# Attention and FFT feed-forward layer on 16,384 rows: the feed-forward matrix made among the products of groups 0 and 1, two more PSUM banks and a written-out order for the last batch's second stage, and z spread over 128 rows

## Chip, cores and metric

One core of a Trainium2 chip. The metric is the device time of one launch in microseconds (us), median of the runs; lower is better.

## What is computed

x has 8 batches of 2048 rows of 512 numbers, in float32. Cut to what matters:

```python
def attn(x):                      # 16 heads of 32
    q = elu(x @ Wq.T + bq) + 1;  k = elu(x @ Wk.T + bk) + 1;  v = x @ Wv.T + bv
    kv = einsum('nshd,nshm->nhmd', k, v)              # sum over the 2048 rows of a batch
    z = 1 / einsum('nlhd,nhd->nlh', q, k.sum(1) + 1e-6)
    hs = einsum('nlhd,nhmd,nlh->nlhm', q, kv, z).reshape(b, s, h) @ Wd.T + bd + x
    return layernorm(hs) * gamma + beta
def ffn(x):                       # w is a given complex 512 x 512 matrix
    return real(ifft(fft(x) @ w)) + bias
x = x + layernorm(attn(layernorm(x)))
x = x + layernorm(ffn(layernorm(x)))
```

The FFT, the product with w and the inverse FFT are linear, so the kernel makes one real 512 x 512 matrix M of them (`w_m`), once, and `ffn` is then one product with M.

## The kernel before

Rows are cut into 128 tiles of 128 rows (n or m), four tiles to a group, 16 tiles (four groups) to a batch. The first stage of a tile normalises x (`x1f`), turns it (`transpose_x1`), makes q and k (`project_q`, `project_k`) and adds k'x to four PSUM banks (`outer_kx`). When a batch is complete, its 512 x 512 sum is folded with Wv and Wd into `kvw`. The second stage of a tile takes q, scaled by z, times `kvw` (`attention`), adds x and normalises twice (DVE and POOL: `residual`, `stats_h`, `centre_h`, `affine_h`, `stats_u`, `normalise_u`, `add_x`), turns the result (`transpose_x3`), multiplies by M (`ffn`) and finishes (`square_y` on ACT, `scale_y` on POOL, `finish` on DVE), after which SP stores the tile. Each product of large operands is made of three matmuls (high times high, high times low, low times high: `split_product`, L1081 to L1083), so `attention` and `ffn` are 12 matmuls of 512 columns each.

The program is a software pipeline of 38 steps, written out by hand for each engine. Step t does the first stage of group t and the second stage of group s = t - 4. `step_boundary` is for s that starts a batch, `step_inner` for the other three. Steps 0 to 3 have a first stage alone, steps 32 to 37 a second stage alone. All engines run their own queue in program order and meet at counting semaphores.

- z: `denominators` (PE) makes the sums for a group, ACT copies them (`copy_den`), PE turns them (`turn_denominators`), DVE inverts (`invert`, L698), PE turns them back (`turn_back`, L1170), ACT and DVE split the result into `z_all`, and PE spreads it over 128 columns each (`spread_z`, L1178) for DVE to multiply q with (`q_scaled`). `z_all` and `spread` have 64 rows.
- In `step_inner` DVE stands in this order: `stats_1(m + 4)` (L642, on a tile of x that SP has just asked for), `invert(s)`, `moments_1(m + 4)`, `q_feature(m)`, `z_low(s)`.
- PSUM: banks 0 to 3 for k'x, 4 and 5 for q and k, 6 (`hy_ps`) for `attention` and `ffn` in turn, 7 (`t_ps`) for all turned tiles. `attention(n)` waits until `finish(n - 3)` has read bank 6, `ffn(n)` until `residual(n + 2)` has.
- The opening, ahead of step 0: PE makes M from the given matrices in float32 (`banks[n]` L1222, `m_product` L1235; float32 matmuls appear as two records each, 96 records in all), DVE folds, subtracts and splits (L809 to L851), and step 0 waits for M as a whole:

```python
            pe.wait_ge(m_lo_ok, C)
            pe.wait_ge(wsplit_lo, 1)
```

Of the kernel before, what the change touches and what calls it, by code (L numbers as in the profile page):

```python
# [5 lines left out]
P = 128  # L6
# [19 lines left out]
LAST = D - 1  # L26

# [11 lines left out]
def group_ok(s):  # L39
    return 0 <= s < NG  # L40
# [11 lines left out]
def build(nc, x, wq, wk, wv, wd, rows, bd, gamma, beta, wr, wi, fbias, dft, dft_mid, consts, spread_f, out):  # L52
    with ExitStack() as ctx:
# [6 lines left out]
        def sems(name, n):  # L60
# [31 lines left out]
        xb = sb("xb", [P, 3, D])  # L92
        h = sb("h", [P, 2, D])
        x2 = sb("x2", [P, 3, D])
        x3 = sb("x3", [P, D])
# [20 lines left out]
        wr_sb, wi_sb = x1f[:, 0:4, :], kx_T  # L116
        cosm, sinm, w_cos, w_sin, wq_sb = (q_T[:, j] for j in range(5))
        wk_sb = kx_T
        s_T = w_vT
        row_bc = xb  # L120
        fb, mid, spread_sb = x2[:, 0, :], x2[:, 1, :], x2[:, 2, :]
# [5 lines left out]
        hy_ps = banks[6]  # L127
        t_ps = banks[7]

        ksum_ps, zrow_b, kv_bank, den_b = banks[3], banks[3], banks[2], banks[1]  # L130
        kvw_ps = [banks[0], banks[2], banks[3], banks[1]]


        wr_in, wi_in, cos_in, sin_in, cst_in, row_in, wq_in, wk_in, wv_in, bc_in = (
            sem(n) for n in "wr_in wi_in cos_in sin_in cst_in row_in wq_in wk_in wv_in bc_in".split())
        folded, wsub, wsplit_hi, wsplit_lo, m1_ps, st_ok, m2_ps, mc_ok, m_hi_ok, m_lo_ok, su_dve, setup_dve, setup_pool = (
            sem(n) for n in ("folded wsub wsplit_hi wsplit_lo m1_ps st_ok m2_ps mc_ok m_hi_ok m_lo_ok su_dve "
                             "setup_dve setup_pool").split())
# [26 lines left out]
        def _(sp):  # L165
# [5 lines left out]
            def load_xb(n):  # L171
                if tile_ok(n):
                    wait(sp, x2_ok, n - 2)
                    sp.dma_start(xb[:, n % 3, :], x[n * P:(n + 1) * P, :]).then_inc(xb_in[n % 3], 16)
# [11 lines left out]
            sp.dma_start(wr_sb, chunked(wr)).then_inc(wr_in, 16)  # L186
            sp.dma_start(cosm, chunked(dft[0])).then_inc(cos_in, 16)
            sp.dma_start(wi_sb[:], chunked(wi)).then_inc(wi_in, 16)
            sp.dma_start(sinm, chunked(dft[1])).then_inc(sin_in, 16)
            sp.dma_start(wq_sb, chunked(wq)).then_inc(wq_in, 16)  # L190
            for n in range(3):
                sp.dma_start(row_bc[:, n, :], rows[n].partition_broadcast(P)).then_inc(row_in, 16)
# [1205 lines left out]
```

## Time and profile before

| | |
|---|---|
| median of 3 runs | 2344.48 us (2343.74 to 2347.44) |
| profiled execution: its own time, its span | 2343.88 us, 2342.1 us |
| busy share of the span: PE, DVE, ACT, POOL | 93%, 67%, 43%, 40% |
| start of step 0, of step 2, of step 32 (PE) | 65.5 us, 138.4 us, 2061.5 us |
| DMA, mean over the span | 52 GB/s |

Every step starts with `project_q(0, t)` on PE, so its first matmul of `bank<-x_T,w_qT` tells the steps apart; step 32, which has none, is told by `attention(110)`. A busy PE is not a PE at its peak: its records overlap, and count of matmuls over time says more. The column PEclk is the granted TensorE clock as a share of 2.4 GHz (0.50 is 1.2 GHz). Names in the profile drop the numbers of buffers: `bank` is any PSUM bank, `x_T` is `x1_T` or `x3_T`, `x` is `x2` or `x3`.

### The profile page before, as it was taken

What the parts mean: (1) busy time and instruction counts of PE and PEld (TensorE: products, weight loads), DVE (VectorE), ACT (ScalarE), POOL (GpSimd) and SP (SyncE); (2) the same over time, 40 slices, a digit from 0 to 9 for tenths busy, and PEclk for the clock granted to TensorE, in tenths of its full rate; (3) what the DMA queues carried; (4) which work ended last, traced back from release to release, by engine and by line L of the source; (5) the groups of instructions that cost most, each with busy time, mean ns of one, the idle gap of its engine ahead of it and who ended that gap; (6) DMA issues with size and microseconds to landing.
All of it is one profiled execution on the core that took longest, in us unless ns stands there. A gap on an engine that the chain in (4) does not pass through costs nothing.

```text
span 2342.1 us, 29217 instructions
## 1 busy us (share of the span) xinstructions
PE 2189.3 (93%) x9824; PEld 1673.6 (71%) x9824; DVE 1572.4 (67%) x2775; ACT 996.9 (43%) x1783; POOL 944.0 (40%) x1799
## 2 busy tenths in 40 slices
PE   7899999999999999999999999999999999976665
PEld 3677677777777777777777777777778777754444
DVE  5443677777767777777777777777677777665554
ACT  2454444444444444444444444444444444322111
POOL 1222344444444444434444444434444444423332
PEclk9999999999999999999999999999999999997888
DMA  4101111121112111121111111111111111111110
GB/s 176 52 30 50 32 55 50 37 64 55 55 45 72 41 50 41 50 64 55 46 54 58 53 46 44 54 59 50 54 55 46 61 38 54 37 37 36 36 36 32
DMA packets 65123, 120.72 MB, mean 52 GB/s; under 512 B 6928, under 2 KB 7056, under 8 KB 64976
## 3 DMA queue, kind: packets, MB, share of 16 engines
q1 hardware_dynamic: 64976, 118.86, 15.8%
q8 instruction: 80, 1.31, 0.2%
q14 instruction: 67, 0.55, 0.1%
HBM read 85.28 MB, written 33.55 MB: 51 GB/s over the span
## 4 chain that ended last, share of the span: by engine, by line
PE 63%; DVE 18%; POOL 7%; issue 5%; DMA 4%; ACT 3%; SPq 0%; ACTq 0%; POOLq 0%; DVEq 0%
PE bank L1081 18%; PE bank L1083 17%; PE bank L1082 17%; DMA xa<-x_dram 3%; PE bank L1178 2%; DVE x L782 2%; DVE h L757 2%; PE bank L1093 2%; POOL veh L260 1%; DVE h L730 1%; PE bank L1201 1%; DVE bnh L737 1%; PE bank L1151 1%; DVE bnx L787 1%; DVE x_T L798 1%
## 5 line engine op out<-in xcount | busy, mean ns | idle before, releaser
L1081 PE MATMUL bank<-kvw,q_hl 128*128 128x512 f32 x512 | 224.2, 438 | 39.6 <-DVE x L804 33.4
L301 POOL TENSOR_TENSOR x_hl<-x1f,x_hl 128x512 fp32r<-128x512 f32 x128 | 165.4, 1292 | 212.8 <-ACT x_hl L393 212.8
L308 POOL TENSOR_TENSOR q_hl<-q_T,q_hl 128x512 fp32r<-128x512 f32 x128 | 165.9, 1297 | 178.7 <-ACT q_hl L393 178.7
L1081 PE MATMUL bank<-w_m,x_T 128*128 128x512 f32 x512 | 211.6, 413 | 27.7 <-DVE x_T L798 27.7
L1081 PE MATMUL bank<-x_T,w_qT 128*128 128x512 f32 x512 | 214.3, 419 | 5.5 <-DVE w_m L851 4.0
L1082 PE MATMUL bank<-kvw,q_hl 128*128 128x512 f32 x512 | 212.8, 416 | 0.0
L1083 PE MATMUL bank<-kvw,q_hl 128*128 128x512 f32 x512 | 212.7, 415 | 0.0
L1081 PE MATMUL bank<-w_kT,x_T 128*128 128x512 f32 x512 | 208.3, 407 | 1.6 <-DVE q_T L662 1.6
L1081 PE MATMUL bank<-k_hl,x_hl 128*128 128x512 f32 x512 | 208.6, 408 | 1.0 <-DVE k_hl L674 1.0
L1083 PE MATMUL bank<-w_m,x_T 128*128 128x512 f32 x512 | 204.2, 399 | 0.0
L1082 PE MATMUL bank<-w_m,x_T 128*128 128x512 f32 x512 | 203.6, 398 | 0.0
L1082 PE MATMUL bank<-x_T,w_qT 128*128 128x512 f32 x512 | 201.5, 394 | 0.0
L1083 PE MATMUL bank<-x_T,w_qT 128*128 128x512 f32 x512 | 201.2, 393 | 0.0
L1083 PE MATMUL bank<-w_kT,x_T 128*128 128x512 f32 x512 | 200.8, 392 | 0.0
L1083 PE MATMUL bank<-k_hl,x_hl 128*128 128x512 f32 x512 | 200.6, 392 | 0.0
L1082 PE MATMUL bank<-w_kT,x_T 128*128 128x512 f32 x512 | 199.7, 390 | 0.0
L1082 PE MATMUL bank<-k_hl,x_hl 128*128 128x512 f32 x512 | 199.4, 389 | 0.0
L730 DVE SCALAR_TENSOR_TENSOR h<-xb,r,bank 128x512 f32<-128x512 f32 x128 | 95.4, 746 | 141.2 <-PE bank L1083 141.2
L393 ACT ACTIVATE x_T<-bank 128x512 fp32r<-128x512 f32 x256 | 149.8, 585 | 83.2 <-PE bank L1201 76.3
L414 ACT ACTIVATE e_q<-bank 128x512 f32<-128x512 f32 x128 | 76.4, 597 | 253.6 <-PE bank L1083 249.6
L492 ACT ACTIVATE junk<-bank 128x512 bf16<-128x512 f32 x128 | 75.5, 590 | 234.9 <-PE bank L1083 234.9
L757 DVE SCALAR_TENSOR_TENSOR h<-h,rsh,beta_bc 128x512 f32<-128x512 f32 x128 | 120.6, 942 | 80.5 <-POOL rsh L262 80.4
(129 smaller groups left out, 4993.9 us busy)
## 6 DMA issues: line engine op xcount, KB each, us to landing
xa<-x_dram SPq DMA_DIRECT2D x128, 256.0 KB, 2.8
xb<-x_dram SPq DMA_DIRECT2D x128, 256.0 KB, 2.6
out_dram<-x SPq DMA_DIRECT2D x128, 256.0 KB, 2.1
w_d<-wd_dram SPq DMA_DIRECT2D x32, 256.0 KB, 2.9
q_T<-dft_dram SPq DMA_DIRECT2D x2, 1024.0 KB, 9.7
x1f<-wr_dram SPq DMA_DIRECT2D x1, 1024.0 KB, 5.3
kx_T<-wi_dram SPq DMA_DIRECT2D x1, 1024.0 KB, 9.8
q_T<-wq_dram SPq DMA_DIRECT2D x1, 1024.0 KB, 13.9
```

The lines of the kernel that those rows point to most:

```text
L301: pool.tensor_tensor(x1_hl[:, m % 2, 1, :], x1f[:, m % 5, :], x1_hl[:, m % 2, 0, :], ALU.subtract).then_inc(x1lo_ok, 1)
L308: pool.tensor_tensor(q_hl[:, n % 2, 1, :, :], q_T[:, s % 5, :, i * P:(i + 1) * P], q_hl[:, n % 2, 0, :, :], ALU.subtract).then_inc(qlo_ok, 1)
L393: return act.activation(dst, src, ACT.Copy)
L414: act.activation(e_q[:], mm_ps[m % 2][:], ACT.Relu, scale=-1.0).then_inc(rq_ok, 1)
L492: act.activation(junk[:], hy_ps[:], ACT.Square, accum_out=ssq[:, n % 2:n % 2 + 1]).then_inc(ysq_ok, 1)
L730: dve.scalar_tensor_tensor(out=h[:, j, :], in0=xb[:, n % 3, :], scalar=r1[:, n:n + 1], in1=hy_ps[:], op0=ALU.mult, op1=ALU.add).then_inc(h ...
L757: dve.scalar_tensor_tensor(out=h[:, j, :], in0=h[:, j, :], scalar=rsh[:, j:j + 1], in1=beta_bc[:], op0=ALU.mult, op1=ALU.add).then_inc(a_o ...
L782: dve.tensor_tensor(x2[:, n % 3, :], xb[:, n % 3, :], h[:, n % 2, :], ALU.add).then_inc(x2_ok, 1)
L1081: pe.matmul(dst, left_hi, right_hi, start=start, stop=False, **kw)
L1082: pe.matmul(dst, left_hi, right_lo, start=False, stop=False, **kw)
L1083: return pe.matmul(dst, left_lo, right_hi, start=False, stop=stop, **kw)
L1093: mm = pe.transpose(t_ps[:, j * P:(j + 1) * P], x1f[:, m % 5, j * P:(j + 1) * P], ident)
```

## The change

1. **Opening.** The first stage starts as soon as x and Wq are there. The four float32 products of M's first half (`dft_product`) and the four of its second (`m_product`) stand at the end of step 0 and between the products of step 1, all in bank 6; DVE's, ACT's and POOL's work for M is written between that of the first two groups. SP's loads are in another order. Buffers of the second stage (`late`), `kx_T`, `q_T` and `den_sb` hold the matrices until then.
2. **Inner and boundary steps.** On DVE `invert(s)` and `q_feature(m)` stand ahead of `stats_1(m + 4)`; in boundary steps `q_feature` and `copy_kx` do. Three more small exchanges on ACT, POOL and SP.
3. **Last batch.** From tile 112 on `attention` uses banks 4 and 5 in turn and `ffn` banks 6 and 0, so `attention(n)` waits for `residual(n - 2)` and `ffn(n)` for `finish(n - 2)`. The z items of groups 29 to 31 use banks 1, 2 and 3. From step 33 on DVE, ACT and POOL follow a written-out list, PE a `step_tail`.
4. **z** is spread from 128 rows, those beyond the 32 used ones being zero.

```diff
-                    wait(pe, fin_ok, n - 2)
+                    if n < 3:
+                        wait(pe, h_ok, n)
+                    elif n < TAIL:
+                        pe.wait_ge(fin_ok, n - 2)
+                    elif n < TAIL + 2:
+                        pe.wait_ge(k_ok, NT + n - TAIL - 1)
+                    else:
+                        pe.wait_ge(h_ok, n - 1)
...
-                    pe.wait_ge(h_ok, min(n + 3, NT))
+                    if n < TAIL:
+                        pe.wait_ge(h_ok, min(n + 3, TAIL))
+                    elif n == TAIL + 1:
+                        pe.wait_ge(kvf_ok, C * NB)
+                    else:
+                        pe.wait_ge(fin_ok, n - (n > TAIL))
...
+        def h_bank(n):
+            return banks[6] if n < TAIL else banks[4 + n % 2]
+
+        def y_bank(n):
+            return banks[6] if n < TAIL or n % 2 == 0 else banks[0]
...
             def step_inner(t):
                 s, m = t - LAG, 4 * t
                 n = 4 * s
+                invert(s)
+                q_feature(m)
                 stats_1(m + 4)
-                invert(s)
+                z_low(s)
                 moments_1(m + 4)
-                q_feature(m)
-                z_low(s)
                 residual(n - 2)
...
                 centre_h(n - 2)
+                stats_1(m + 5)
+                q_scaled(n)
                 affine_h(n - 2)
-                q_scaled(n)
-                stats_1(m + 5)
...
+            def step_open(t):
+
+                m = 4 * t
+                project_q(0, t)
+                if t:
+                    dft_product(1)
+                outer_kx(m - 1)
+                project_q(1, t)
+                project_q(2, t)
+                if t:
+                    dft_product(2)
+                project_q(3, t)
+                project_k(m)
+                if t:
+                    dft_product(3)
...
+                first_stage_turns(m + 7)
+                outer_kx(m + 2)
+                if t:
+                    m_product(3)
+                else:
+                    dft_product(0)
...
+            def step_tail(t):
+
+                s = t - LAG
+                n = 4 * s
+                if group_ok(s):
+                    turn_denominators(s)
+                attention(n - 2)
+                if group_ok(s):
+                    turn_back(s)
+                turns_free(NT, n - 4)
+                transpose_x3(n - 4)
+                ffn(n - 4)
+                if group_ok(s):
+                    spread_z(0, s)
+                    spread_z(1, s)
+                attention(n - 1)
...
-        z_all = sb("z_all", [2 * HR, D], F32R)
-        spread = sb("spread", [2 * HR, C, P], F32R)
+        z_all = sb("z_all", [P, D], F32R)
+        spread = sb("spread", [P, C, P], F32R)
```

**Place 1.** DVE at the start of step 6, an inner step, before; `bn` is `bn1`, and the reciprocal into `z_row` is `invert`.

```order
295 L642 BN_STATS bn<-xa 128x6
296 L698 RECIPROCAL z_row<-bank 128x64
297 L648 BN_AGGR mv<-bn 128x2
298 L662 SCALAR_TENSOR_TENSOR q_T<-bank,e_q 128x512
299 L704 TENSOR_TENSOR z_all<-bank,z_all 16x512
300 L730 SCALAR_TENSOR_TENSOR h<-xb,r,bank 128x512
```

There the reciprocal stands behind the statistics of a newly loaded tile. The same place on DVE after the change, where `late` is the buffer that holds `xb`, `x2` and `h`:

```order
298 L942 RECIPROCAL z_row<-bank 128x64
299 L906 SCALAR_TENSOR_TENSOR q_T<-bank,e_q 128x512
300 L886 BN_STATS bn<-xa 128x6
301 L948 TENSOR_TENSOR z_all<-bank,z_all 16x512
302 L892 BN_AGGR mv<-bn 128x2
303 L976 SCALAR_TENSOR_TENSOR late<-late,r,bank 128x512
```

The reciprocal has moved ahead of those statistics and of `q_feature`.

**Place 2.** DVE in the last batch, about tile 124, before, with the numbers of the banks: `h<-xb,r1,bank6` is `residual`, the row with `rsy` is `finish`, that with `mvu,rsu` is `normalise_u`.

```order
2717 L770 BN_STATS bnu<-h 128x6
2718 L776 BN_AGGR mvu<-bnu 128x2
2719 L764 TENSOR_SCALAR h<-h,mvu,rsu 128x512
2720 L782 TENSOR_TENSOR x2<-xb,h 128x512
2721 L804 SCALAR_TENSOR_TENSOR x2<-bank6,rsy,x2 128x512
2722 L787 BN_STATS bnx<-x2 128x6
2723 L793 BN_AGGR mvx<-bnx 128x2
2724 L730 SCALAR_TENSOR_TENSOR h<-xb,r1,bank6 128x512
```

`normalise_u` follows its moments at once there, and every product is read from bank 6. The same tiles on DVE after the change:

```order
2708 L1018 BN_STATS bnu<-late 128x6
2709 L1024 BN_AGGR mvu<-bnu 128x2
2710 L976 SCALAR_TENSOR_TENSOR late<-late,r1,bank4 128x512
2711 L1052 SCALAR_TENSOR_TENSOR late<-bank0,rsy,late 128x512
2712 L1046 TENSOR_TENSOR x3_T<-bank7,x3_T 128x512
2713 L983 BN_STATS bnh<-late 128x6
2714 L989 BN_AGGR mvh<-bnh 128x2
2715 L1012 TENSOR_SCALAR late<-late,mvu,rsu 128x512
```

Between the second pair of moments and `normalise_u`, where nothing stood, there now stand the next tile's `residual`, from a bank of its own, the `finish` of an older tile, and more.

**Place 3.** DVE in step 0 after the change, where before no work for M is left: rows with `late` as the only source are folds of the given matrices (L1065 to L1071), L1083 is a weight's subtraction, L906 is `q_feature`.

```order
19 L1065 COPY q_T<-late 128x4
20 L892 BN_AGGR mv1<-bn1 128x2
21 L1067 TENSOR_TENSOR q_T<-late 128x4x255
22 L906 SCALAR_TENSOR_TENSOR q_T<-bank4,e_q 128x512
23 L1069 COPY q_T<-late 128x4
24 L1071 TENSOR_TENSOR kx_T<-late 128x4x255
25 L886 BN_STATS bn1<-xa 128x6
26 L892 BN_AGGR mv1<-bn1 128x2
27 L906 SCALAR_TENSOR_TENSOR q_T<-bank5,e_q 128x512
28 L906 SCALAR_TENSOR_TENSOR q_T<-bank4,e_q 128x512
29 L1083 TENSOR_TENSOR w_vT<-w_vT,late 128x1536
```

Each `q_feature` of group 0, for which `project_q(u + 2)` waits, has a piece of M's or a weight's work ahead of it.

## Rows read from the trace of the kernel before

**Rows 1.** Sums over stretches: length, busy us (records) of PE, PEld, DVE, ACT, POOL; PEclk, DMA share, GB/s

```profile
0.00:65.50 65.50, 48.28 (x113) 21.70 (x113) 36.05 (x57) 13.26 (x15) 8.54 (x19) 0.95 0.48 170
65.50:138.40 72.90, 69.99 (x308) 55.63 (x309) 29.26 (x49) 38.67 (x64) 18.36 (x32) 0.98 0.14 40
138.40:2061.50 1923.10, 1890.36 (x8742) 1467.45 (x8741) 1350.67 (x2395) 890.26 (x1598) 827.23 (x1564) 1.00 0.16 50
...
2116.50:2320.00 203.50, 130.87 (x462) 92.77 (x461) 117.22 (x205) 40.06 (x77) 69.55 (x141) 0.85 0.11 34
```

**Rows 2.** Waits of PE from 65 to 2062: us in total, times, longest

```profile
PE bank L1170 <- DVE z_row L698: 25.2, 20, 3.0
...
PE bank L1151 <- DVE kx_T L678: 1.8, 5, 0.6
PE bank L1183 <- DMA w_d<-wd_dram: 1.5, 1, 1.5
```

**Rows 3.** Timeline of step 9: start, length, engine, line, tiles, idle before

```profile
609.08 0.69 DVE L642 BATCH_NORM_STATS2 bn<-xa 128x6 f32<-128x512 f32 x1 [3.35 <-DMA xa<-x_dram]
609.69 0.54 DVE L698 RECIPROCAL z_row<-bank 128x64 f32<-128x64 f32 x1
...
610.29 0.61 PE L1170 MATMUL bank<-cst,z_row 128*16 128x128 f32 x4 [1.05 <-DVE z_row L698]
```

**Rows 4.** Timeline of step 31, which has no tile m + 4

```profile
2000.52 0.56 DVE L698 RECIPROCAL z_row<-bank 128x64 f32<-128x64 f32 x1 [0.80 <-PE bank L1164]
...
2003.08 0.60 PE L1170 MATMUL bank<-cst,z_row 128*16 128x128 f32 x4
```

**Rows 5.** Groups of DVE from 2116 to 2320: busy, mean ns, idle before

```profile
L757 DVE SCALAR_TENSOR_TENSOR h<-h,rsh,beta_bc 128x512 f32<-128x512 f32 x14 | 13.6, 970 | 8.9 <-POOL rsh L262 8.9
...
L730 DVE SCALAR_TENSOR_TENSOR h<-xb,r,bank 128x512 f32<-128x512 f32 x15 | 11.2, 747 | 54.4 <-PE bank L1083 54.4
...
L764 DVE TENSOR_SCALAR h<-h,mvu,rsu 128x512 f32<-128x512 f32 x14 | 7.6, 546 | 10.1 <-POOL rsu L262 10.1
```

**Rows 6.** `residual` (L730) from 2101 to 2320: durations, first and last start

```profile
L730 DVE SCALAR_TENSOR_TENSOR h<-xb,r,bank x16: 746/747/748, 2101.9 to 2317.2; 128x512 f32<-128x512 f32 x16
```

**Rows 7.** Timeline of DVE on tile 118 to 120, one tile's chain

```profile
2220.55 0.75 DVE L730 SCALAR_TENSOR_TENSOR h<-xb,r,bank 128x512 f32<-128x512 f32 x1 [3.96 <-PE bank L1083]
...
2221.95 0.67 DVE L798 TENSOR_TENSOR x_T<-bank,x_T 128x512 fp32r<-128x512 f32 x1
...
2229.43 0.18 DVE L793 BATCH_NORM_AGGREGATE mvx<-bnx 128x2 f32<-128x6 f32 x1
```

**Rows 8.** Timeline: POOL and DVE at once, 2210 to 2212

```profile
2210.11 1.30 POOL L308 TENSOR_TENSOR q_hl<-q_T,q_hl 128x512 fp32r<-128x512 f32 x1
2210.17 1.78 DVE L757 SCALAR_TENSOR_TENSOR h<-h,rsh,beta_bc 128x512 f32<-128x512 f32 x1 [0.71 <-POOL rsh L262]
```

**Rows 9.** Sums over one `attention` and one `ffn` of the last batch

```profile
2208.90:2211.40 2.50, 2.50 (x12) 1.91 (x11) 1.78 (x2) 0.00 (x0) 2.42 (x3) 1.00 0.01 3
2201.10:2206.10 5.00, 5.00 (x12) 3.91 (x13) 1.12 (x3) 0.63 (x1) 2.23 (x4) 0.50 0.20 52
```

**Rows 10.** Timeline of the opening: PE, DVE, ACT, POOL

```profile
14.26 24.30 PE L1222 MATMUL bank<-q_T 128*128 128x512 f32 x56 [0.18 <-DMA q_T<-dft_dram]
...
19.08 1.76 DVE L825 TENSOR_TENSOR q_T<-q_T,xb 128x1536 f32<-128x1536 f32 x1 [5.05 <-DMA xb<-rows_dram]
...
21.60 1.91 ACT L393 ACTIVATE w_qT<-q_T 128x2048 fp32r<-128x2048 f32 x1 [19.60 <-DVE q_T L826]
...
23.50 2.38 POOL L268 TENSOR_SCALAR nm<-mv,r 128x1 f32<-128x1 f32 x1
23.54 2.29 DVE L830 TENSOR_TENSOR w_qT<-q_T,w_qT 128x2048 fp32r<-128x2048 f32 x1 [0.36 <-ACT w_qT L393]
```

**Rows 11.** Tile x1f from 603 to 668: durations, first and last start

```profile
L1093 PE MATMUL bank<-cst,x1f x16: 271/272/273, 636.3 to 657.7; 128*128 128x128 f32 x16
...
L400 ACT ACTIVATE x1f<-xa,nm,r x4: 805/810/815, 611.6 to 645.4; 128x511 f32<-128x511 f32 x4
```

More of the change, by code:

```diff
@@ L26 @@
 LAST = D - 1
+TAIL = NT - BT
 def wait(eng, sem, count):
@@ L981, in step_boundary @@
                 copy_kx(b, 2)
+                stats_1(m + 4)
+                moments_1(m + 4)
                 residual(n - 2)
@@ L1076, in _ @@
                     step_inner(t)
+            invert(29)
+            residual(114)
+            stats_h(114)
+            z_low(29)
+            x3t_low(112)
+            moments_h(114)
+            centre_h(114)
+            affine_h(114)
+            stats_u(114)
+            moments_u(114)
+            q_scaled(116)
+            normalise_u(114)
+            q_scaled(117)
+            add_x(114)
+            finish(112)
+            stats_x(114)
+            q_scaled(118)
+            residual(115)
@@ new lines, in _ @@
+            affine_h(116)
+            stats_u(116)
+            moments_u(116)
+            finish(114)
+            normalise_u(116)
+            add_x(116)
+            residual(117)
+            stats_x(116)
+            x3t_low(115)
+            moments_x(116)
+            stats_h(117)
+            moments_h(117)
+            centre_h(117)
+            affine_h(117)
+            stats_u(117)
+            invert(30)
+            moments_u(117)
+            finish(115)
+            normalise_u(117)
@@ new lines, in _ @@
+            add_x(117)
+            residual(118)
+            z_low(30)
+            x3t_low(116)
+            stats_x(117)
+            stats_h(118)
+            moments_x(117)
+            moments_h(118)
+            centre_h(118)
+            affine_h(118)
+            q_scaled(120)
+            stats_u(118)
+            q_scaled(121)
+            moments_u(118)
+            finish(116)
+            residual(119)
+            q_scaled(122)
+            normalise_u(118)
+            q_scaled(123)
@@ new lines, in _ @@
+            stats_x(119)
+            stats_u(120)
+            moments_x(119)
+            moments_u(120)
+            finish(118)
+            normalise_u(120)
+            residual(121)
+            add_x(120)
+            stats_h(121)
+            stats_x(120)
+            x3t_low(119)
+            moments_x(120)
+            moments_h(121)
+            centre_h(121)
+            affine_h(121)
+            stats_u(121)
+            moments_u(121)
+            invert(31)
+            normalise_u(121)
@@ new lines, in _ @@
+            add_x(121)
+            finish(119)
+            residual(122)
+            stats_x(121)
+            z_low(31)
+            x3t_low(120)
+            stats_h(122)
+            moments_x(121)
+            moments_h(122)
+            centre_h(122)
+            affine_h(122)
+            stats_u(122)
+            q_scaled(124)
+            moments_u(122)
+            q_scaled(125)
+            finish(120)
+            normalise_u(122)
+            add_x(122)
+            q_scaled(126)
@@ new lines, in _ @@
+            add_x(125)
+            stats_x(125)
+            finish(123)
+            residual(126)
+            moments_x(125)
+            stats_h(126)
+            x3t_low(124)
+            moments_h(126)
+            centre_h(126)
+            affine_h(126)
+            stats_u(126)
+            moments_u(126)
+            normalise_u(126)
+            add_x(126)
+            finish(124)
+            stats_x(126)
+            residual(127)
+            moments_x(126)
+            x3t_low(125)
```

852 lines of the change are left out of this document (668 added, 184 removed).

## Prediction, made before the changed kernel ran

> **What bounds the kernel now.** I read the sums over stretches first. They cut the span in four: an opening of 65.5 us, steps 0 and 1 (72.9 us), a main part of 1923 us in which PE is busy 98% of the time at full clock, and a last batch in which PE is busy 64% of the time, its clock is 0.85, and DVE is busy 58% [rows 1]. So the main part is bound by PE, and there only PE's own waits can be won. The last batch is bound by no engine but by a chain through several of them. The chain is seen in DVE's groups: of its idle time there, 54.4 us stand ahead of `residual`, which waits for `attention` [rows 5]; and `attention` stands behind `finish` of an older tile, because both use bank 6.
>
> PE's waits in steps 0 to 31 are nearly all one: `turn_back` (L1170) waits 20 times for the inverted sums, 25.2 us together [rows 2]. The timeline of a step says why: the reciprocal is ready to go, but stands behind the statistics of a tile whose load lands at 609.08, after DVE sat idle 3.35 us for it. It ends at 610.2, and PE's row starts there after 1.05 us of waiting [rows 3]. Step 31 has no such tile: its reciprocal starts at 2000.52, 2.56 us ahead of `turn_back` at 2003.08, which shows no wait [rows 4].
>
> **The change, part by part.** The sum is made against the profiled execution's own time, 2343.9 us, which is 0.6 us under the median of the runs; the 1.8 us around its span stay.
>
> *Inner and boundary steps.* Putting `invert` ahead of `stats_1` makes every inner step like step 31, so the 25.2 us of waits go [rows 2, 4]. PE's next work follows in order, and what it waits for next is `z_low`, which also stands ahead of nothing slow any more but the same `stats_1`: `attention` (12 products, 2.5 us at full clock [rows 9]) covers it. What is late next is `stats_1(m + 4)` itself, behind one more instruction of 0.7 us; it leads to `x1f`, made at 611.6 and turned by PE at 636.3 [rows 11], so 24.7 us cover it. In boundary steps `copy_kx` gains likewise, 1.8 us, and the one wait for Wd, 1.5 us, goes with the loads' new order [rows 2]. Bounds: nothing won (each wait gives way to another) and 30 us. I take **28.5 us**, all that the rows hold, since step 31 shows a gap of 2.6 us between the reciprocal's start and its need.
>
> *Last batch.* Today 15 tiles take 2317.2 - 2101.9 = 215.3 us, 14.35 us each [rows 6]. With banks of their own `attention(n)` no longer waits for `finish(n - 3)`. Two chains are left, and the slower sets the pace.
> DVE: 117.2 us busy in 203.5 us [rows 1] is 8.27 us for each tile of 14.35. To it come the wait for `rsh`, 8.9/14 = 0.64 us, which mostly stays, and that for `rsu`, 10.1/14 = 0.72 us [rows 5], of which the `finish` or `residual` now written into it hides two thirds. That makes 8.27 + 0.64 + 0.24 = 9.15 us. One tile's chain read off the timeline agrees: 2220.55 to 2229.61, 9.06 us with both waits and without z's share [rows 7].
> PE: from `x3t_low` to `ffn` 0.7 us, `ffn` 2.5, `attention` 2.5, 0.1 to `residual`, and from `residual` to the next `x3t_low` 1.4 us (2220.55 to 2221.95 [rows 7]): 7.2 us at full clock. z's sums, turns and spreads stand on PE between these; I put them at 1.4 us a tile, an estimate from four spreads, eight turns and a set of sums in 4 tiles. So 8.6 us at full clock. At 1.2 GHz both products take 5.0 us [rows 9], which makes 13.6 us. The clock now falls after PE has stood idle between `ffn` and `attention`, and that gap goes; a gap of 2 to 3 us ahead of `ffn` stays, so it will still fall at times. With a clock of 0.85 as now [rows 1], 30% of the time at the low level, the 5 us of products take about 1.7 us more: 10.3 us.
> The bounds are 9.15 us and 13.6 us. I take 10.3 us, nearer the lower because the idle time shrinks. 15 x (14.35 - 10.3) = **61 us**. The first and last tiles win little: `attention(112)` waits for q, not for a bank, and the end is one chain through all engines.
>
> A price is hidden in the new order: more of DVE's two-operand work meets POOL's `q_low`. Where they met, `affine_h` took 1.78 us, and its mean in the last batch is 0.97 us [rows 5, 8]. That mean is in the 8.27 us already. The Trainium skill (GPSIMD Engine Reference, 1. Specifications) says that POOL shares its SBUF interfaces with DVE, with contention for DVE instructions that have two SBUF inputs; the trace agrees by the 1.78 us. By that rule each of POOL's 1.3 us passes could cost DVE a full microsecond, and the last batch would be up to 15 us slower than my sum.
>
> *Opening.* The work is not less. M's 96 records of float32 matmul at 24.30/56 = 0.434 us are 41.7 us [rows 10], and they move behind the start of step 0. When can step 0 start? x lands at about 3.5 us; statistics 0.9, POOL's scales 3.3 (its first `nm` took 2.38), then `x1f`, turn and split twice: about 13 us. Then Wq's subtraction 1.8 + 0.7 with one statistic between, 0.6; ACT's split 1.9; DVE's split 2.3; two tiles' turns and splits and Wk's 1.76 between them, 3.2 in all: 13 + 10.5, **about 24 us** [rows 10]. Step 2 then starts at 24 + 72.9 + 41.7 = 138.6 us, against 138.4 now. New waits come with place 3: `q_feature(0)` stands behind Wk's split and a fold. I put them at 3 us, which is what steps 0 and 1 wait now (72.9 - 69.99 [rows 1]). So the opening is worth **0**, with bounds of -5 us (all ready earlier, no waits) and +12 us (a late load of wr, wv or wi in DVE's queue holds every `q_feature` behind it).
>
> *z over 128 rows* costs nothing: a matmul's time goes by its columns in all these rows, and they stay 512; and it is made once.
>
> Sum: 2343.9 - 28.5 - 61 - 0 = **2254 us**.
>
> **Rivals.**
> *The clock stays low in the last batch.* If the gap ahead of `ffn` lets the clock fall for each tile, the pace is PE's, 12.5 to 13.6 us, say 13.0: 15 x 2.7 = 40 us more, 2294 us. For it: 0.85 today with gaps of 1.5 to 4 us. Against: the largest of these is the one that goes. The Trainium skill (TensorE: Matmul & The Clock Gate, A second HAM failure mode: psum-queue depth-cycling) holds that cycling through PSUM banks with small idle times between groups makes the clock swing between its levels, which speaks against this change; no row here has such cycling yet.
> *DVE is kept full.* If residual, finish and z's work fill all of DVE's waits and PE keeps up, 9.1 us a tile: 18 us less, 2236 us. For it: 8.27 us busy.
> *The opening comes late*, as in its upper bound: 2266 us. For it: one SP queue with six 1 MB loads, and DVE in strict order.
> *The waits come back.* `turn_back` or `z_low` waits as long for something else: 2254 + 28 = 2282 us. Against it: step 31.
> *Slower than before.* `stats_1(m + 4)` moved back makes `x1f` late, and PE waits in `transpose_x1`. It would have to eat the 24.7 us of cover [rows 11] and then 89.5/27 = 3.3 us more in each of 27 steps; at 3.5 us it would be 2349 us. One instruction of 0.7 us doesn't do that.
>
> **How the numbers follow.** Forecast as summed 0.50; low clock 0.17; DVE full 0.15; late opening 0.11; waits back 0.05; slower 0.02. The range from 2230 to 2290 us takes in the first, third, fourth and fifth and a half of the second, with bounds of 9.15 us (-17 us) and of the opening's +12 us. A measurement of this kernel tells about 0.2%, 4.7 us, from no change; all cases but the last are far outside it: faster 0.97, same 0.01, slower 0.02.
>
> **What would show it.** Right: L1170's wait gone in steps 5 to 30; inner steps of 63.5 us where 65.2 and 64.6 were; `residual(112)` to `residual(127)` in some 155 us; step 2 starting at 138 +/- 5 us. Wrong: a new releaser ahead of L1170 or `transpose_x1`; PEclk of 0.75 or less in the last batch; DVE idle on PE as long as now; step 2 after 145 us. The prediction fails most easily by the last batch's pace, each 1 us of which is 15 us.

## The result, and the profile after

The changed kernel takes 2230.37 us (median of 4 runs, 2226.6 to 2233.78) where the one before takes 2344.78 us (4 runs, 2343.74 to 2347.44): the ratio is 0.951, with a 95% interval of 0.9492 to 0.9528. That is 114 us, against the 90 us forecast: the sign and the two large terms held in the main, but a third was set at nothing and is not. The profiled execution took 2233.78 us, the longest of the four; its span is 2232.0 us. One run of a kernel below, the changed one with 64 rows, took 3083.59 us at a granted clock of 0.653 and is left out of that kernel's median.

The sums over stretches answer to [rows 1]. The columns are the same; the stretches are the time ahead of step 0, steps 0 and 1, the part from step 2 to shortly before the last batch's second stage, and the stretch from `residual(112)` to `residual(127)`:

```profile
0.00:25.00 25.00, 4.42 (x17) 2.90 (x17) 12.16 (x17) 8.49 (x10) 6.14 (x19) 1.00 0.71 228
25.00:136.30 111.30, 110.15 (x405) 74.36 (x405) 51.65 (x86) 42.66 (x68) 20.58 (x32) 1.00 0.20 69
136.30:2007.50 1871.20, 1854.73 (x8743) 1472.19 (x8741) 1361.45 (x2399) 885.86 (x1598) 836.68 (x1564) 1.00 0.16 52
2047.70:2207.90 160.20, 121.83 (x484) 91.84 (x482) 123.62 (x216) 41.63 (x81) 75.74 (x149) 0.87 0.15 46
```

Step 0 starts at 25.0 us, step 2 at 136.3. With the times at which `residual` starts for three tiles, the span falls into five pieces:

| piece, us | before | after | measured | forecast |
|---|---|---|---|---|
| start to step 2 | 138.4 | 136.3 | -2.1 | 0 |
| step 2 to `residual(110)` | 1926.1 | 1874.2 | -51.9 | -28.5 |
| `residual(110)` to `residual(112)` | 37.4 | 37.2 | -0.2 | 0 |
| `residual(112)` to `residual(127)` | 215.3 | 160.2 | -55.1 | -61 |
| `residual(127)` to the end | 24.9 | 24.1 | -0.8 | 0 |

Nearly all of the surprise stands in the second row, where PE is the bound. PE's waits from 25 to 2007 us (us in total, times, longest; `turn_back` is L1747 now, the matmuls of every large product L1656 to L1658) answer to [rows 2]:

```profile
PE bank L1656 <- DVE k_hl L918: 8.7, 21, 1.0
PE bank L1656 <- POOL q_hl L331: 1.7, 6, 0.3
PE bank L1763 <- DMA w_d<-wd_dram: 1.6, 1, 1.6
```

No row of `turn_back` is left. In its place stands a small new wait, for `k_low` (L918), 0.2 us in most steps and 1.0 in five of them. The wait for Wd is still there, 1.6 us: the loads' new order did not take it. The timeline of step 9 shows the reciprocal and PE's row as in [rows 3, 4]: 2.55 us lie between the start of the one and that of the other, and `stats_1` now stands behind.

```profile
591.76 0.56 DVE L942 RECIPROCAL z_row<-bank 128x64 f32<-128x64 f32 x1 [0.80 <-PE bank L1741]
592.99 0.69 DVE L906 SCALAR_TENSOR_TENSOR q_T<-bank,e_q 128x512 f32<-128x512 f32 x1 [0.67 <-ACT e_q L528]
594.42 0.69 DVE L886 BATCH_NORM_STATS2 bn<-xa 128x6 f32<-128x512 f32 x1 [0.74 <-DMA xa<-x_dram]
...
594.31 0.60 PE L1747 MATMUL bank<-cst,z_row 128*16 128x128 f32 x4
```

The steps shrank by more than this wait, though: the inner ones of a batch from 65.2, 64.6 and 63.6 us to 62.6 (63.7 where the wait of 1.0 us stands), 62.6 and 61.5, the boundary step from 72.7 to 71.4, which had no such wait to lose.

DVE's groups of the last batch (busy, mean ns, idle before) answer to [rows 5], the starts of `residual` (L976) to [rows 6]. L1005 is `affine_h`, L1052 `finish`, L976 `residual`, L1012 `normalise_u`, L955 `q_scaled`:

```profile
L1005 DVE SCALAR_TENSOR_TENSOR late<-late,rsh,beta_bc 128x512 f32<-128x512 f32 x15 | 13.3, 886 | 14.2 <-POOL rsh L285 14.1
...
L1052 DVE SCALAR_TENSOR_TENSOR late<-bank,rsy,late 128x512 f32<-128x512 f32 x15 | 11.1, 741 | 5.2 <-POOL rsy L285 5.2
L976 DVE SCALAR_TENSOR_TENSOR late<-late,r,bank 128x512 f32<-128x512 f32 x15 | 11.1, 741 | 10.4 <-PE bank L1658 10.4
...
L1012 DVE TENSOR_SCALAR late<-late,mvu,rsu 128x512 f32<-128x512 f32 x16 | 9.6, 602 | 5.9 <-POOL rsu L285 5.8
L955 DVE TENSOR_TENSOR q_T<-bank,q_T 128x512 f32<-128x512 f32 x12 | 8.2, 680 | 2.2 <-PE bank L1758 2.2
```

```profile
L976 DVE SCALAR_TENSOR_TENSOR late<-late,r,bank x16: 726/741/748, 2047.7 to 2207.9; 128x512 f32<-128x512 f32 x16
```

Not all of the 10.4 us ahead of `residual` belong to this stretch. The longest of the waits in them ends where `residual(112)` starts, at 2047.7:

```profile
DVE late L976 <- PE bank L1658: 10.4, 7, 6.1
```

So within the stretch the wait for `attention` fell from 54.4 us to 10.4 - 6.1 = 4.3, and a tile takes 160.2/15 = 10.68 us instead of 14.35.

### The profile page after: what moved, and what is told of

It is laid out like the page before. It is cut to its first block, busy times and chain, and to the rows that moved or that the text cites. A ratio compares the mean times of both kernels' runs of the same rounds, so it can differ in the third digit from the quotient of the medians.

```text
span 2232.0 us, 29241 instructions
## 1 busy us (share of the span) xinstructions
PE 2132.7 (96%) x9824; PEld 1671.4 (75%) x9824; DVE 1582.0 (71%) x2775; ACT 992.4 (44%) x1783; POOL 955.0 (43%) x1799
## 4 chain that ended last, share of the span: by engine, by line
PE 65%; DVE 16%; POOL 11%; issue 5%; ACT 3%; DMA 1%; SPq 0%; POOLq 0%; ACTq 0%; DVEq 0%
PE bank L1656 19%; PE bank L1658 18%; PE bank L1657 18%; DVE late L1005 2%; PE bank L1668 2%; POOL q_hl L331 2%; PE bank L1792 2%; POOL r L285 2%; DVE bnu L1018 1%; PE bank L1728 1%; PE bank L1735 1%; PE bank L1818 1%; DVE q_T L906 1%; PE bank L1763 1%; DVE late L1030 1%
## 5 line engine op out<-in xcount | busy, mean ns | idle before, releaser
L1656 PE MATMUL bank<-w_m,x_T 128*128 128x512 f32 x512 | 215.6, 421 | 41.1 <-DVE x_T L1046 40.7
L324 POOL TENSOR_TENSOR x_hl<-x1f,x_hl 128x512 fp32r<-128x512 f32 x128 | 170.6, 1333 | 194.3 <-ACT x_hl L502 194.3
L1656 PE MATMUL bank<-kvw,q_hl 128*128 128x512 f32 x512 | 210.6, 411 | 9.3 <-POOL q_hl L331 8.3
L1656 PE MATMUL bank<-k_hl,x_hl 128*128 128x512 f32 x512 | 210.9, 412 | 8.7 <-DVE k_hl L918 8.7
L1656 PE MATMUL bank<-x_T,w_qT 128*128 128x512 f32 x512 | 210.6, 411 | 1.9 <-DVE x_T L898 1.4
L1657 PE MATMUL bank<-w_m,x_T 128*128 128x512 f32 x512 | 209.8, 410 | 0.0
L1658 PE MATMUL bank<-w_m,x_T 128*128 128x512 f32 x512 | 209.5, 409 | 0.0
L1656 PE MATMUL bank<-w_kT,x_T 128*128 128x512 f32 x512 | 208.2, 407 | 0.8 <-DVE q_T L906 0.8
L1657 PE MATMUL bank<-kvw,q_hl 128*128 128x512 f32 x512 | 203.0, 397 | 0.0
L1658 PE MATMUL bank<-kvw,q_hl 128*128 128x512 f32 x512 | 202.9, 396 | 0.0
L1658 PE MATMUL bank<-x_T,w_qT 128*128 128x512 f32 x512 | 201.2, 393 | 0.0
L1658 PE MATMUL bank<-k_hl,x_hl 128*128 128x512 f32 x512 | 201.0, 392 | 0.0
L1658 PE MATMUL bank<-w_kT,x_T 128*128 128x512 f32 x512 | 200.8, 392 | 0.0
L1005 DVE SCALAR_TENSOR_TENSOR late<-late,rsh,beta_bc 128x512 f32<-128x512 f32 x128 | 123.8, 967 | 90.4 <-POOL rsh L285 90.2
L502 ACT ACTIVATE k_hl<-k_f 128x512 fp32r<-128x512 f32 x128 | 80.9, 632 | 207.2 <-DVE k_f L912 205.4
```

The source lines that it names most:

```text
L324: pool.tensor_tensor(x1_hl[:, m % 2, 1, :], x1f[:, m % 5, :], x1_hl[:, m % 2, 0, :], ALU.subtract).then_inc(x1lo_ok, 1)
L502: return act.activation(dst, src, ACT.Copy)
L1005: dve.scalar_tensor_tensor(out=h[:, j, :], in0=h[:, j, :], scalar=rsh[:, j:j + 1], in1=beta_bc[:], op0=ALU.mult, op1=ALU.add).then_inc(a_o ...
L1656: pe.matmul(dst, left_hi, right_hi, start=start, stop=False, **kw)
L1657: pe.matmul(dst, left_hi, right_lo, start=False, stop=False, **kw)
L1658: return pe.matmul(dst, left_lo, right_hi, start=False, stop=stop, **kw)
```

## The experiments

Each ratio is to the kernel before, run on the same chip, with its 95% interval. The theory to test was that of the prediction (waits of `turn_back` gone, banks and order in the last batch, rows of z worth nothing); the rival was that the 128 rows of z are themselves worth some 30 us.

### One part alone

**128 rows of z, in the kernel before** (the constants and loads of the two arrays grow likewise):

```diff
-        z_all = sb("z_all", [2 * HR, D], F32R)
-        spread = sb("spread", [2 * HR, C, P], F32R)
+        z_all = sb("z_all", [128, D], F32R)
+        spread = sb("spread", [128, C, P], F32R)
```

> The kernel before with z spread from 128 rows instead of 64 and nothing else. Theory A (the 64-row products hold PE up at both of their edges: start to start they take 0.75 us with the product ahead of them, those of 128 rows 0.47): 128 products of spread_z x 0.28 us = 31 to 36 us off, so about 2311 us, and inner steps of 64.1 us where 65.2 were. Theory B (as predicted, the rows cost nothing; the steps are shorter for another reason, such as the order of q_feature): within 3 us of 2344.

Measured: 2327.99 us, ratio 0.9923 (0.99 to 0.9945), 18 us less than before (2346.14). So the rows are worth time, but of the expected 31 to 36 us only half arrived. PE's waits from 340 to 1900 us (the window of all such rows below) say where the rest went:

```profile
PE bank L1170 <- DVE z_row L698: 22.9, 18, 1.9
PE bank L1081 <- DVE k_hl L674: 9.0, 18, 0.5
```

In the same stretch of the kernel before, `turn_back` waits 21.2 us and `k_low` (L674) not at all. PE came earlier to both meeting points and waited there: 1.7 + 9.0 = 10.7 us given back.

**`invert` and `q_feature` first, in the kernel before:**

```diff
-                stats_1(m + 4)
                 invert(s)
-                moments_1(m + 4)
                 q_feature(m)
+                stats_1(m + 4)
                 z_low(s)
+                moments_1(m + 4)
```

> The kernel before with DVE's first five items of step_inner in the changed order (invert, q_feature, stats_1, z_low, moments_1) and nothing else. Theory A and the prediction: the waits of turn_back go, 25 us off, about 2319 us, L1170 with no wait. Theory B (the order brings more than the waits that the rows show): 45 us or more off, below 2300 us. Rival from the prediction (the waits come back elsewhere): 2340 us or more.

Measured: 2319.99 us, 0.9884 (0.9862 to 0.9905), 26 us less; inner steps 63.4, 63.4 and 62.3 us, and one row of waits left:

```profile
PE bank L1151 <- DVE kx_T L678: 2.0, 6, 0.5
```

This is the term of 28.5 us, and nothing took the wait's place.

**Banks alone, in the kernel before** (`h_bank` and `y_bank` with their waits from tile 112 on, as in the change's first hunk; DVE's, ACT's and POOL's order and z's banks as before):

> The kernel before with attention in banks 4 and 5 and ffn in banks 6 and 0 from tile 112 on, with the waits that go with it, in the old order of every engine. If the banks alone make the last batch faster: 35 to 50 us off, about 2300 us. If the old order keeps the chain together (finish and residual stand in the same places of DVE's queue, so PE is still waited for): 10 to 25 us off, about 2325 us.

Measured: 2320.92 us, 0.989 (0.987 to 0.991), 25 us less. `residual(112)` to `(127)` takes 2291.0 - 2109.8 = 181.2 us, 12.08 us a tile, with this wait for `attention` left (L737 is `residual` here; 6.2 of the 24.8 us stand ahead of `residual(112)`, so 18.6 belong to the stretch):

```profile
L737 DVE SCALAR_TENSOR_TENSOR h<-xb,r,bank 128x512 f32<-128x512 f32 x15 | 11.0, 736 | 24.8 <-PE bank L1090 24.8
```

The banks give 34.1 of the last batch's 55.1 us, of which 3.6 and 3.8 are lost again just ahead of and behind it (41.0 and 28.7 us for the third and the fifth piece of the table). The rest of the change there (the written-out order, with z's banks) gives the other 21 us on top and takes those losses back; the order without the banks was not run.

**All but the opening** (the changed kernel with the opening of before):

> The kernel before with every part of the change except the opening: M is still made ahead of step 0. By the two traces the opening is worth 2.1 us (step 2 starts at 138.4 us before and 136.3 after), so 2232 us, 2 us above the changed kernel. If the opening is worth what its 24 us of idle PE time promised, 2245 us or more.

Measured: 2233.03 us, 0.9516 (0.9493 to 0.9539); step 2 starts at 139.3 us instead of 136.3. The opening is worth 2 to 3 us, which the medians of the two kernels alone would hardly show. The last batch, with the same lists on every engine, took 157.7 us in the profiled execution here and 160.2 in the changed kernel's, so a difference of 2 or 3 us between single executions of that stretch says nothing.

### The rows of z

**The changed kernel with 64 rows:**

```diff
-        z_all = sb("z_all", [P, D], F32R)
-        spread = sb("spread", [P, C, P], F32R)
+        z_all = sb("z_all", [2 * HR, D], F32R)
+        spread = sb("spread", [2 * HR, C, P], F32R)
```

> The changed kernel with z spread from 64 rows again and nothing else. Theory A (each 64-row product costs PE 0.28 us more): 4 x 0.28 = 1.1 us in each of 28 steps, 31 us, of which the waits of 0.2 us per step for k_low give back some 5: 2253 to 2261 us, inner steps of 63.5 us. Theory B (rows free): within 3 us of 2230.

Measured: 2257.7 us, the median of three runs, 0.9623 (0.9607 to 0.9639). So the rows are worth 27 us in the changed kernel, 20.0 of them between step 2 and `residual(110)` (1894.2 against 1874.2). Its steps are 63.4, 63.4, 62.3 and 72.3 us, the inner ones those of the kernel with `invert` moved alone, and very nearly the 63.5 us that the prediction gave. Without the rows the forecast of 2254 would have been 4 us off, in part by luck: the last batch wins 7 us less than forecast (161.3 us for the 15 tiles), and the piece from step 2 on wins 3 more.

Where is the time? Not in the spread's own record. The timelines of PE around one spread (L1178, L1758) of the kernel before, of the changed one, of one with 96 rows and of one with a second spread tell it by the starts (start, length, line):

```profile
619.89 0.40 PE L1083 MATMUL bank<-w_m,x_T 128*128 128x512 f32 x1
620.21 0.50 PE L1178 MATMUL bank<-z_all,spread 64*128 64x512 f32 x1
620.64 0.51 PE L1081 MATMUL bank<-x_T,w_qT 128*128 128x512 f32 x1
```

```profile
603.53 0.40 PE L1658 MATMUL bank<-w_m,x_T 128*128 128x512 f32 x1
603.76 0.40 PE L1758 MATMUL bank<-z_all,spread 128*128 128x512 f32 x1
604.00 0.39 PE L1656 MATMUL bank<-x_T,w_qT 128*128 128x512 f32 x1
```

From the product ahead of the spread to the one behind it, start to start, are 0.75 us with 64 rows and 0.47 with 128, where plain neighbours follow each other after 0.23 to 0.24 us. The medians over all spreads are 0.746 and 0.465. With four spreads in each of the 28 steps that have a first and a second stage, 112 x 0.28 = 31 us.

The weight loads (PEld) at the same two places show what PE does differently. Before, and then after:

```profile
620.21 0.18 PEld L1178 LDWEIGHTS bank<-z_all,spread 64*128 64x128 f32 x1 [0.37 <-issue]
620.64 0.19 PEld L1081 LDWEIGHTS bank<-x_T,w_qT 128*128 128x128 f32 x1 [0.24 <-issue]
```

```profile
603.53 0.19 PEld L1758 LDWEIGHTS bank<-z_all,spread 128*128 128x128 f32 x1
603.76 0.19 PEld L1656 LDWEIGHTS bank<-x_T,w_qT 128*128 128x128 f32 x1
```

With 128 rows each load starts with the product ahead of its own, 0.23 us early (0.231 in the median of the 128 spreads). With 64 rows the spread's load starts at 620.21 and that of the next product at 620.64, each with its own product (0.002 us ahead in the median, at both edges). So at the change of rows, on the way in and on the way out, the load is not hidden behind a product.

**96 rows, in the kernel before:**

```diff
-        z_all = sb("z_all", [128, D], F32R)
-        spread = sb("spread", [128, C, P], F32R)
+        z_all = sb("z_all", [96, D], F32R)
+        spread = sb("spread", [96, C, P], F32R)
```

> The kernel before with z spread from 96 rows. If any count of rows under 128 holds PE up at both edges: about 2345 us, as before, and 0.75 us from the product ahead of a spread to the one behind it. If the price goes with the rows left out: about 2336 us, 0.6 us. If only 64 rows or fewer cost: about 2328 us, 0.47 us, as with 128 rows.

```profile
613.63 0.40 PE L1083 MATMUL bank<-x_T,w_qT 128*128 128x512 f32 x1
613.86 0.40 PE L1178 MATMUL bank<-z_all,spread 96*128 96x512 f32 x1
614.10 0.40 PE L1081 MATMUL bank<-w_m,x_T 128*128 128x512 f32 x1
```

Measured: 2325.9 us, 0.9907 (0.989 to 0.9923), as with 128 rows. The weights of a spread are loaded 0.232 us ahead of it here. So the price is not in proportion to missing rows: 96 rows pay nothing, 64 pay in full.

**Each spread made twice, with 64 rows:**

```diff
+                pe.matmul(t_ps[:], spread[:, u, :], z_all[:], start=True, stop=True)
                 pe.matmul(t_ps[:], spread[:, u, :], z_all[:], start=True, stop=True).then_inc(zb_done, 1)
```

> The kernel before with every 64-row product of spread_z made twice, one right behind the other, into the same bank. If the price is one of changing between 128 and 64 rows, paid at the two edges, the second product adds its own stream time alone, 0.22 us: 112 x 0.22 = 25 us where PE is the bound and 128 x 0.22 in all, about 2371 us. If each 64-row product pays 0.28 us by itself, 0.50 us each: about 2402 us.

```profile
621.70 0.39 PE L1083 MATMUL bank<-x_T,w_qT 128*128 128x512 f32 x1
622.02 0.49 PE L1178 MATMUL bank<-z_all,spread 64*128 64x512 f32 x1
622.35 0.39 PE L1179 MATMUL bank<-z_all,spread 64*128 64x512 f32 x1
622.67 0.50 PE L1081 MATMUL bank<-w_m,x_T 128*128 128x512 f32 x1
```

Measured: 2374.57 us, 1.0121 (1.0106 to 1.0136), 28 us more. From the product ahead to the one behind are 0.97 us, 0.23 more than with one spread: the second costs what any product costs. The 0.28 us are therefore paid once for a visit, at the change from 128 rows to 64 and back. The Trainium skill (TensorEngine Tiling (Array Packing), Tiling Modes, Key Properties) states that a change of tiling mode drains TensorE; in its list of configurations 64 rows are a mode of their own beside that of 128. By that rule a spread over 64 rows pays on the way in and out and one over 128 does not; the timelines agree, with 0.28 us for both ways and a weight load that waits at each of the two edges. That a drain is what the load waits for is not shown, and 96 rows, which the list does not have, go with 128 here.

### How the parts add up

**128 rows and `invert` first together, in the kernel before:**

> The kernel before with both z over 128 rows and the first five items of step_inner in the changed order. Alone they took 18 and 26 us. If they add up: 2300 us. If the wait of turn_back, which took part of the rows' gain when alone, goes with the order: 2292 to 2296 us, and what is left to the main part of the changed kernel (8 us) comes from the other exchanges in the steps, which shorten the new wait for k_low from 0.5 to 0.2 us.

Measured: 2299.2 us, 0.9799 (0.9784 to 0.9814), 47 us less, where the parts alone gave 18 and 26. In each inner step 0.5 us of waiting for `k_low` stays, in some 0.7 to 1.0, 11.1 us in 18 waits.

**The same, with the third exchange of the change:**

```diff
-                affine_h(n - 2)
-                q_scaled(n)
                 stats_1(m + 5)
+                q_scaled(n)
+                affine_h(n - 2)
```

> The kernel before with z over 128 rows, the five items of step_inner exchanged, and also q_scaled(n) and stats_1(m + 5) ahead of affine_h(n - 2), as in the change. Without the last exchange it takes 2299 us, with a wait of 0.50 us per inner step in front of outer_kx, for k_low. If that exchange makes the first q_scaled, and with it the spreads, the q tiles and k's chain on ACT, earlier: the wait falls to 0.2 us, inner steps to 62.6 us, about 2292 us. If the 7 us that the changed kernel's main part is shorter by come from the boundary steps and other engines: within 2 us of 2299, inner steps 62.8 to 63.0 us.

Measured: 2291.61 us (before 2348.03), 0.9771 (0.9749 to 0.9794), some 8 us less again. The wait for `k_low` falls to 0.2 us in most steps:

```profile
PE bank L1081 <- DVE k_hl L674: 6.2, 16, 1.0
```

Step 2 to `residual(110)` now takes 1877.1 us, of which the changed kernel's 1874.2 is 2.9 us away (boundary steps and the other small exchanges, not taken apart further). So that piece's 51.9 us are: rows and `invert` 44.7 (1926.1 - 1881.4), third exchange 4.3, rest 2.9. The medians gave the third exchange some 8 us. What is beyond the 4.3 stands mostly in the last batch, where the 15 tiles took 210.5 us in the one profiled execution and 215.2 in the other; the kernel with the 128 rows alone took 211.6, so this is not put down to the exchange.

### The last batch

**`invert` of groups 30 and 31 later in DVE's list.** In the changed kernel DVE stands still ahead of it for `turn_denominators` (L1741), which PE has behind a product:

```profile
2152.79 0.56 DVE L942 RECIPROCAL z_row<-bank 128x64 f32<-128x64 f32 x1 [2.15 <-PE bank L1741]
```

```diff
             stats_u(117)
-            invert(30)
             moments_u(117)
             finish(115)
             normalise_u(117)
+            invert(30)
```

(and `invert(31)` from ahead of `normalise_u(121)` to behind `add_x(121)`.)

> The changed kernel with invert(30) and invert(31) later in DVE's list, behind normalise_u or add_x, since DVE stands 2 to 3 us in front of each waiting for PE's turned sums while work is ready. If that stall is on the path: 3 to 4 us off, about 2227 us. If z then comes late and attention(120) and (124) wait: within 2 us of 2230.

Measured: 2230.07 us, 0.9504 (0.9489 to 0.9518), the changed kernel's time, with 160.5 us for the 15 tiles. The theory that this stall sets the pace falls. The stall itself was 3.0 us in two waits (not 2 to 3 us in each, as expected), and it is gone; in its place DVE's waits for `rsy` grew from 5.2 us to 7.2 and those for `rsu` from 5.8 to 7.0.

**PE kept busy.** Ahead of every `ffn` from tile 112 on, 6 or 10 products whose result is overwritten stand in PE's queue, before its wait for the turned tile. They are extra work; the output does not depend on them.

```diff
+                        for _ in range(10):
+                            pe.matmul(y_bank(n)[:], w_m[:, 0, 0, 0:P], w_m[:, 0, 1, :], start=True, stop=True)
+                        pe.wait_ge(x3lo, n + 1)
```

> The changed kernel, where from tile 112 on PE makes six products that nobody needs, in the bank of the coming ffn, while it waits for x3t_low. If the clock that falls in those gaps (PEclk 0.87 over the last batch) costs what the prediction gave it (10.7 us a tile against 9.1 to 9.6 of DVE): the clock rises to 0.97 or more and 8 to 15 us go, about 2219 us. If DVE's and POOL's chain sets the pace and the slow products hide in it: within 4 us of 2230. If the six products (1.4 us at full clock, 2.6 at the lower) run into the ffn: slower, up to 2240 us.

> As e7_fill6, with ten products, 2.3 us at full clock. If the clock is what counts: as fast as six or up to 4 us faster. If they run into the ffn: some 0.5 us a tile slower than with six.

Measured with 6: 2220.19 us, 0.9462 (0.9444 to 0.9479). With 10: 2217.88 us (2216.4 to 2220.55), 0.9453 (0.9439 to 0.9467). The row from `residual(112)` to `residual(127)` with 10:

```profile
2045.10:2194.40 149.30, 135.10 (x617) 103.38 (x616) 121.91 (x216) 42.07 (x81) 77.42 (x149) 0.99 0.16 50
```

The granted clock is 0.99 instead of 0.87, a tile takes 9.95 us instead of 10.68, and 133 more records of products stand in the stretch: 10.9 us less. (With 6 products the clock is 0.97 and the stretch 150.9 us.) Nothing else in the work of any engine was changed, so this is what the low clock costs there.

**Less of `q_low`.** From tile 112 on POOL subtracts only 8 of every 128 columns of q's low part, so the low part of q in the last batch is incomplete; all else is the changed kernel.

> The changed kernel, where POOL's q_low subtracts 8 of every 128 columns from tile 112 on (the low half of the other columns of q is left as it was, so those outputs are not the reference's). If POOL's long passes hold DVE's two-operand instructions and the small scales behind them: affine_h, add_x and centre_h fall to 0.75, 0.69 and 0.75 us from 0.89, 0.86 and 0.87, and 0.5 to 1 us a tile go: 8 to 15 us, about 2219 us. If not on the path: within 3 us of 2230.

```profile
L1006 DVE SCALAR_TENSOR_TENSOR late<-late,rsh,beta_bc 128x512 f32<-128x512 f32 x15 | 11.3, 751 | 12.5 <-POOL rsh L285 12.4
L998 DVE SCALAR_TENSOR_TENSOR late<-late,mvh,gamma_bc 128x512 f32<-128x512 f32 x15 | 11.2, 748 | 0.3
...
L1031 DVE TENSOR_TENSOR late<-late 128x512 f32<-128x512 f32 x16 | 11.0, 687 | 0.2
```

Measured: 2217.95 us, 0.9453 (0.9437 to 0.9469); 147.3 us for the 15 tiles, 9.82 each. `affine_h` takes 751 ns instead of 886, `centre_h` 748 instead of 867, `add_x` 687 instead of 862. DVE's busy time falls from 123.6 to 115.7 us, 0.53 us a tile. The clock rose too, to 0.93, so the 0.86 us a tile are not all contention.

**Filled at both places** (the 10 products, and 20 more ahead of `attention(112)`, where PE waits for `q_low`):

> e7_fill10 (the changed kernel with ten unused products ahead of each ffn of the last batch) with twenty more ahead of attention(112), where PE stands idle for 6.6 us until q_low(112). If the clock counts there too: attention(112) at full clock, 2 to 3 us less than e7_fill10, about 2215 us. If ffn(110) and the boundary's DVE work set the pace there: 2218 us.

Measured: 2218.0 us (2215.49 to 2219.02), 0.9447 (0.943 to 0.9464), as with the 10 alone. But the timeline of PE says that this run did not make what it was to test:

```profile
2034.32 4.74 PE L1771 MATMUL bank<-w_m 128*128 128x512 f32 x20
2041.12 0.79 PE L1656 MATMUL bank<-kvw,q_hl 128*128 128x512 f32 x1 [2.06 <-POOL q_hl L331]
2041.71 0.63 PE L1657 MATMUL bank<-kvw,q_hl 128*128 128x512 f32 x1
2042.13 0.63 PE L1658 MATMUL bank<-kvw,q_hl 128*128 128x512 f32 x1
```

The 20 products end 2.06 us before `attention(112)`, and its first products follow each other after 0.59, 0.42 and then 0.43 us all the same, the distance of the low level (0.23 at the high one). From its first product to the turning of the next tile are 4.41 us, against 4.49 with the 10 alone. So whether the low clock at that place costs anything stays open. These two kernels, at 2218 us, are the fastest of those that make the whole output and beat both kernels of the change.

## Why the prediction was off, point by point

- **What bounds the kernel**: right, PE up to tile 112, a chain behind it.
- **Inner steps, 28.5 us**: right. Alone it gave 26 us by the medians and 27.7 between step 2 and `residual(110)` (1926.1 - 1898.4), and no wait took its place. One part of it did not come, the wait for Wd: 1.6 us, as before.
- **"z over 128 rows costs nothing: a matmul's time goes by its columns in all these rows"**: this is the step that failed, the term of 0 in the sum. It measured 27 us in the changed kernel. A product's own stream did not get longer or shorter; what the term left out is the change between 64 and 128 rows, 0.28 us on each visit. The rows read were lengths, and in those hardly anything stood against 0: the main part's full-size products show 0.4 us, the spreads 0.5. Starts would have told. In the timeline of before, the products around a spread stand 0.75 us apart where two plain intervals make 0.47. No bound was given for the term either, and it was ranked with no rival; so the forecast is 24 us above the result with this one term of 27 us, and the result stands at the very end of its range, 2230 us. The nearest of its cases, 2236 us, rests on another mechanism. The order of the parts matters as well: alone the rows gave 18 us, because PE ran into `turn_back` and `k_low`.
- **The third exchange** (`stats_1(m + 5)` and `q_scaled(n)` ahead of `affine_h(n - 2)`): in the change's diff, but not priced. Between step 2 and `residual(110)` it is worth 4.3 us with 128 rows. With 64 it is worth nothing in the inner steps: they are 63.4, 63.4 and 62.3 us in the changed kernel with 64 rows and with `invert` alone.
- **Last batch, 61 us**: the banks and the order took the wait for `attention` away, as said, and the size is 6 us high. The pace was read wrongly, though. The prediction gave DVE 9.15 us a tile and let PE, at a clock that is low for part of the time, set it with 10.3. By DVE's own account of a tile:

| us a tile | forecast | measured |
|---|---|---|
| busy | 8.27 | 123.6/15 = 8.24 |
| waits for `rsh` | 0.64 | 0.94 |
| for `rsu` | 0.24 | 0.39 |
| for `rsy` | 0 | 0.35 |
| for PE (products, clock, z) | 1.15 | (4.3 + 3.0 + 2.2)/15 = 0.63 |
| short gaps | 0 | 0.13 |
| sum | 10.3 | 10.68 |

 The low clock and PE cost less than thought (0.73 us by the filled kernel, 0.63 by the waits, for 1.15), POOL's scales more: three short waits of 1.68 us together, where the forecast had two of 0.88. DVE with these waits needs 9.9 us a tile before any wait for PE, and PE adds 0.63; the two errors partly cancel, which is luck. The wait for `rsy` stood in the trace of the kernel before (from 2100 to 2320) and was left out of the sum:

```profile
DVE x L804 <- POOL rsy L262: 3.9, 5, 1.8
```

 The 1.7 us for the clock were high as well: 30% of the time at the low level makes that only if nearly all of it falls on the products; evenly spread, their 5 us become 5/0.85 = 5.9. Where the clock is low was foreseen: before, mostly in `attention` (as at 2201.1, the second row of [rows 9]), behind waits for `finish` of up to 4.7 us; after, in 10 of the 15 `ffn`, in part or whole, behind waits for the turned tile of 2.0 to 4.1 us, and hardly in `attention`.
- **The rule on bank cycling** (the Trainium skill, TensorE: Matmul & The Clock Gate, A second HAM failure mode: psum-queue depth-cycling) gave no true reason against this change: with four banks in turn the granted clock is 0.87 after 0.85, so it is low for part of the time in both, and rival one (2294 us) is out. The turn of the banks alone does not lower it: the filled kernel has the same four in turn, with PE's idle times filled, and 0.99. **The rule on POOL's shared interfaces** (the Trainium skill, GPSIMD Engine Reference, 1. Specifications) is seen (0.53 us of DVE a tile), but the change did not add to it: DVE's busy time per tile is what it was, 8.24 after 8.27.
- **Rival two**, DVE kept full at 9.1 us a tile, comes nearest with 2236 us, for a wrong reason: DVE is busy 77% of the stretch (123.6 of 160.2 us), and even the filled kernel needs 9.95 us a tile.
- **Opening, 0**: right. Step 0 starts at 25.0 (24 was worked out), step 2 at 136.3 (138.6). The rows used for it held less well one by one: POOL's first `nm` took 0.27 us, not 2.38, and a long one, 2.02 us, came later, beside a long pass of DVE:

```profile
12.98 1.75 DVE L1083 TENSOR_TENSOR q_T<-q_T,late 128x1536 f32<-128x1536 f32 x1
...
17.90 2.29 DVE L1091 TENSOR_TENSOR w_qT<-q_T,w_qT 128x2048 fp32r<-128x2048 f32 x1 [1.09 <-ACT w_qT L502]
18.30 2.02 POOL L291 TENSOR_SCALAR nm<-mv,r 128x1 f32<-128x1 f32 x1
...
24.96 0.79 PE L1656 MATMUL bank<-x_T,w_qT 128*128 128x512 f32 x1 [1.41 <-DVE x_T L898]
```

 The long `nm` ends at 20.32, DVE's pass at 20.19. The 2.38 us of [rows 10] are of the same kind: that `nm` ends at 25.88, and DVE's pass of 2.29 us beside it at 25.83. All five of POOL's operations on one column that took more than 1 us ahead of step 2, in both kernels together, ran beside a pass of DVE of 1.2 to 2.3 us and ended 0.05 to 0.13 us after it, so the length follows DVE's order and is not a property of the first `nm`. No run moves one of the two, so the cause is argued.

 What stays open: which of the small exchanges holds the last 2.9 us, why DVE waits 1.68 us a tile for POOL's scales, and what a high clock in `attention(112)` would give.

## What to carry to other kernels

On an engine that is 98% busy, look for time in the intervals between starts, at every place where the kind of instruction changes: a product over 64 rows among products over 128 cost 0.28 us on each visit here, which no duration shows, and 112 visits make more than a stall that has a row of its own. A part that shortens a PE-bound step pays in full only once the next meeting points have moved too (18 us alone, 27 with them), so measure it in the place where it will stand. In a chain through several engines try a bank of its own for each product first (34 of 55 us alone; the order alone was not run), then write the order, and if PE idles in short gaps, products that nobody needs may pay for themselves through the clock (12 us).

## What the runs showed of the hardware beyond what was expected

- A product over 64 rows between products over 128: 0.08 us more to its start, 0.20 more to that of the next, 0.28 together (medians); 96 rows none; a second product over 64 rows next to the first none (0.23 us for it). At both edges the weight load starts with its own product (0.002 us ahead) instead of with the one before (0.23 us ahead).
- Added products of 128x512 (133 records) in a stretch of 149 us raised the granted clock from 0.87 to 0.99 and made the stretch 10.9 us shorter.
- DVE's passes over 128x512 with two SBUF sources took 0.69 to 0.75 us with little of POOL's work beside them, and 0.86 to 0.89 on average with all of it, though where the two met a single one took 1.78 us [rows 8].
- POOL's operations on one column beside a long DVE pass between SBUF buffers: `nm` took 2.02 us (after) and 2.38 us (before) beside one of 2.29 us, ending 0.13 and 0.05 us after it, and 0.27 us where it was POOL's first.
